# A chunked state-space layer and a gated feed-forward on one core: chunk states from high and low parts, low-rank factors folded into the last weights

## The chip, the core and the metric

One NeuronCore of a Trainium2 chip runs the whole program. The metric is the device time of one execution in microseconds, as the median of three runs; the profile is of one more execution.

## The reference

Two sequences of 512 tokens with 512 channels go through a Mamba2 layer and a gated feed-forward, each behind a layer norm and followed by one, with a residual. All data are fp32.

```python
x = x + layernorm(mamba2(layernorm(x)))          # 8192 inner channels, 128 heads of 64, 8 groups, chunks of 128
x = x + layernorm(ffn(layernorm(x)))             # 512 -> 1376 -> 512, rank 16
# mamba2: proj = x @ in_proj.T; gate, xBC, dt = split(proj); xBC = silu(conv4(xBC)); xs, B, C = split(xBC)
#   per head and chunk: cs = cumsum(dt * A)
#     Ydiag  = ((C B^T) * exp(cs_l - cs_s) * tril) @ (xs * dt)
#     states = einsum(B, exp(cs_end - cs), xs * dt);  carried from chunk to chunk by exp(cs_end)
#     Y = Ydiag + einsum(C, previous state, exp(cs)) + xs * D
#   y = Y * silu(gate); y = y * rsqrt(mean square of a group of 1024) * norm_w; out = y @ out_proj.T
# ffn: lin(x, w, a, b) = x @ w.T + 2 * (x @ a.T) @ b.T
#   g = silu(lin(x, w1, A1, B1)) * lin(x, w3, A3, B3);  out = lin(g, w2, A2, B2)
```

## The kernel before

**Numbers.** Most large products are made of three: a tensor is kept as a high part (a cast to fp32r) and a low part (the value less the high part, again fp32r), and `products3` adds high x high, low x high and high x low in one PSUM bank. ScalarE (ACT) makes the high parts of the weights (`high`, L569), GpSimd (POOL) the low parts (`low`, L445). A few products take plain fp32 operands, among them the states (L1316), which PE runs as two records each.

**Work.** A unit is one batch and one group of 16 heads (1024 channels), 16 units in all. The scan is a pipeline of steps t = 0 to 17: in step t unit u = t is projected and convolved, unit v = t - 1 is scanned, and unit w = t - 2 is gated, normalised and projected out. A step has four stages c = 0 to 3, one for each chunk of v. `step_slices` lists the weight slices of a stage: for c = 0 and 1 seven (three x slices and four gate slices in turn), for c = 2 and 3 two x slices. In steps with w even (even t) four out-projection slices come in as well in each of c = 0 and 1; ACT scales them (L584) and VectorE (DVE) makes their low parts (`out_low`, L864). At t = 1 the stages c = 0 and 1 have three slices, at t = 16 four and c = 2 and 3 none.

**Order.** Each engine has its own hand-written list (`step` of each engine) and waits on semaphores. On PE (L1342), for c < 2: after the second slice `y_half(v, c, 0)`, after the fourth `y_half(v, c, 1)` and `states(v, c)`, after the fifth the turns of x for chunk c + 1 (`turn_x`, L1288). DVE (L979) follows it: taps of the convolution (L857) or gating (L945) for each slice, y_half after the second and fourth, `state` after the fourth (L923), `with_dt` (x times dt, L892) and `scores` (L902) after the fifth. ACT starts each slice's convolution (`first_tap`, L627) or applies the gate's silu, then casts the slice four places ahead (L578), and makes the decay factors (L646, L654). POOL makes `xdec`, the decayed x (L482), and the low parts. SyncE (SP) loads the stream of slices into six raw buffers; each load waits until the low part of the slice six before is made.

**Banks.** Three PSUM banks (5, 6, 7) rotate in the order of `m_order` (L271): the product of an entry waits in `m_free` until the entry three places before has been read. The order has the two state halves of chunk c ahead of the two turned halves of chunk c + 1. Three others (0, 1, 2) rotate for the projections. Banks 3 and 4 hold Y.

**Feed-forward.** 11 tiles of 128 hidden channels for each batch. PE runs `up(b, o)` (24 products, and the low-rank terms B1, B3 from an aux slice), then `down(b, o - 1)` (12 products into banks 3 to 6, and two for the low-rank A2 into bank 7). At the end of a batch, bank 7 is copied by ACT (L841), split by DVE (L1203) and multiplied by B2 into the banks (L1502); `final` takes the layer norm's statistics from the banks, normalises, adds the residual on DVE (L1180), and SP stores. `lora_low(1)` is the second batch's A product, ahead of `down(0, 10)`.

## Time and profile before

| | us |
|---|---|
| median of three runs | 1921.78 (1913.68 to 1925.17) |
| the profiled execution | 1921.83 |
| its span in the profile | 1920.0 |
| PE busy | 1825.8 (95%) |
| DVE busy | 1361.3 (71%) |
| ACT busy | 1300.2 (68%) |
| POOL busy | 783.8 (41%) |
| mean granted TensorE clock | 0.984 of 2.4 GHz |

The span runs from the first to the last instruction of the profiled execution; 1.8 us of that execution lie outside it. PE's matmuls are pipelined: a record of 128x512 lasts 0.39 us while the next one starts 0.23 us after it, so sums of PE durations are not PE time, and starts are read instead. In a timeline a number in brackets is idle time of that engine ahead of the instruction, with what ended it.

### The profile page before, as it was taken

The page shows a single profiled execution, that of the slowest core. Times are in us where ns is not written, and L with a number is a line of the kernel's source. Part 1 is how long each engine was busy: PE and PEld are TensorE (multiplying, and loading weights), DVE is VectorE, ACT ScalarE, POOL GpSimd, SP SyncE. Part 2 cuts the span into 40 slices and gives each one's busy share as a digit, 9 for nine tenths or more (in the row PEclk, how much of TensorE's full clock was granted, in tenths as well). Part 3 has the DMA queues.
Part 4 walks back from the last instruction along what each step waited for, and adds up shares of the span by engine and source line. Part 5 has one row for each costly group of instructions (what it writes and reads, how often), then busy time and mean ns, then how long its engine had stood idle before and what let it go on. Part 6 is the DMA issues. An engine that isn't in the chain of part 4 may idle for free.

```text
span 1920.0 us, 28006 instructions
## 1 busy us (share of the span) xinstructions
PE 1825.8 (95%) x9936; PEld 1478.1 (77%) x9936; DVE 1361.3 (71%) x2124; ACT 1300.2 (68%) x2528; POOL 783.8 (41%) x632
## 2 busy tenths in 40 slices
PE   6788999999999999999999999999999999799897
PEld 5566888888878888888878787878787877678685
DVE  4578878787778777877888788777877876542312
ACT  3677868696868676867686768777876864243332
POOL 2132534353434343534344444434443443355452
PEclk9899999999999999999999999999999999899998
DMA  3435433343335333533352425242524253034341
GB/s 119 145 96 164 131 119 96 119 135 119 99 122 146 105 119 112 156 105 119 99 168 100 124 99 167 99 125 99 168 87 124 86 169 89 17 99 114 111 120 57
DMA packets 134250, 222.96 MB, mean 116 GB/s; under 512 B 11616, under 2 KB 65632, under 8 KB 125664
## 3 DMA queue, kind: packets, MB, share of 16 engines
q1 hardware_dynamic: 134112, 221.17, 36.9%
q8 instruction: 81, 1.33, 0.3%
q14 instruction: 57, 0.47, 0.1%
HBM read 215.88 MB, written 5.24 MB: 115 GB/s over the span
## 4 chain that ended last, share of the span: by engine, by line
PE 79%; ACT 11%; DVE 4%; issue 3%; POOL 2%; DMA 1%; SPq 0%; POOLq 0%; DVEq 0%; ACTq 0%
PE bank L1249 21%; PE bank L1251 20%; PE bank L1250 20%; PE bank L1306 5%; ACT pm L646 4%; PE bank L1316 4%; PE bank L1288 3%; PE bank L1298 3%; ACT sg L676 1%; ACT sw_h L578 1%; POOL yT_l L487 1%; ACT L632 1%; DMA raw<-w_stream 1%; PE bank L1274 1%; ACT x_ch L627 1%
## 5 line engine op out<-in xcount | busy, mean ns | idle before, releaser
L449 POOL TENSOR_TENSOR sw_l<-raw,sw_h 128x512 fp32r<-128x512 f32 x334 | 433.0, 1302 | 811.9 <-ACT sw_h L578 811.8
L1249 PE MATMUL bank<-xT_h,sw_h 128*128 128x512 f32 x1336 | 549.7, 411 | 7.5 <-DVE x_ch L945 3.9
L1251 PE MATMUL bank<-xT_l,sw_h 128*128 128x512 f32 x1336 | 526.0, 394 | 0.0
L1250 PE MATMUL bank<-xT_h,sw_l 128*128 128x512 f32 x1336 | 525.2, 393 | 0.0
L857 DVE SCALAR_TENSOR_TENSOR x_ch<-bank,cpar,x_ch 128x511 f32<-128x511 f32 (+2 forms) x384 | 287.1, 748 | 116.2 <-ACT x_ch L627 107.2
L646 ACT ACTIVATE pm<-pm,gs 128x128 f32<-128x128 f32 x1024 | 320.2, 394 | 0.0
L1249 PEld LDWEIGHTS bank<-xT_h,sw_h 128*128 128x128 f32 x1336 | 254.4, 190 | 71.2 <-issue 17.5
L1250 PEld LDWEIGHTS bank<-xT_h,sw_l 128*128 128x128 f32 x1336 | 254.8, 191 | 57.0 <-issue 7.4
L1251 PEld LDWEIGHTS bank<-xT_l,sw_h 128*128 128x128 f32 x1336 | 253.7, 190 | 55.5
L1249 PE MATMUL bank<-wo_h,yT_h 128*128 128x512 f32 x600 | 242.4, 404 | 13.0 <-POOL yT_l L487 13.0
L627 ACT ACTIVATE x_ch<-bank,cpar 128x512 f32<-128x512 f32 x128 | 99.2, 775 | 209.3 <-PE bank L1251 209.1
L1251 PE MATMUL bank<-wo_l,yT_h 128*128 128x512 f32 x600 | 235.9, 393 | 0.0
L1250 PE MATMUL bank<-wo_h,yT_l 128*128 128x512 f32 x600 | 235.7, 393 | 0.0
L487 POOL TENSOR_TENSOR yT_l<-x_ch,yT_h 128x512 fp32r<-128x512 f32 x128 | 164.8, 1303 | 143.9 <-ACT yT_h L667 142.9
L578 ACT CAST sw_h<-raw 128x512 fp32r<-128x512 f32 x334 | 201.8, 610 | 4.6 <-DMA raw<-w_stream 4.2
L902 DVE TENSOR_TENSOR pm<-pm,cb 128x1024 f32<-128x1024 f32 x128 | 151.4, 1224 | 0.0
L1249 PEld LDWEIGHTS bank<-wo_h,yT_h 128*128 128x128 f32 x600 | 113.7, 190 | 41.4 <-issue 19.6
L1306 PE MATMUL bank<-pm,xdt 128*64 128x128 f32 x2048 | 140.2, 279 | 5.5 <-DVE x_ch L920 2.1
L945 DVE TENSOR_TENSOR x_ch<-bank,x_ch 128x512 f32<-128x512 f32 x128 | 88.1, 689 | 67.4 <-ACT bank L636 66.7
L1251 PEld LDWEIGHTS bank<-wo_l,yT_h 128*128 128x128 f32 x600 | 113.8, 190 | 24.9
L1306 PEld LDWEIGHTS bank<-pm,xdt 128*64 128x64 f32 x2048 | 109.5, 137 | 28.6 <-issue 17.7
L1250 PEld LDWEIGHTS bank<-wo_h,yT_l 128*128 128x128 f32 x600 | 114.0, 190 | 22.0
(116 smaller groups left out, 2546.5 us busy)
## 6 DMA issues: line engine op xcount, KB each, us to landing
raw<-w_stream SPq DMA_DIRECT2D x352, 256.0 KB, 4.8
pm<-css SPq DMA_DIRECT2D x64, 1024.0 KB, 4.8
ebc<-ecs SPq DMA_DIRECT2D x96, 256.0 KB, 4.4
raw<-f_stream SPq DMA_DIRECT2D x92, 256.0 KB, 2.9
acc<-x_in SPq DMA_DIRECT2D x8, 256.0 KB, 4.8
gsd<-acc SPq DMA_DIRECT2D x2, 1024.0 KB, 4.9
gs<-gsd SPq DMA_DIRECT2D x16, 128.0 KB, 4.7
x_ch<-x_in SPq DMA_DIRECT2D x8, 256.0 KB, 6.0
```

Source lines behind the costliest of these rows:

```text
L449: pool.tensor_tensor(sw_l[:, d, :], src, sw_h[:, d, :].bitcast(fp32), ALU.subtract).then_inc(s_lo, 1)
L487: pool.tensor_tensor(yT_l[:, d, :, :], x_ch[:, w % 3, 4 * h:4 * h + 4, tok(c)], yT_h[:, d, :, :].bitcast(fp32), ALU.subtract).then_inc(s_y ...
L578: act.copy(sw_h[:, SLOT[what], :], src).then_inc(s_hi, 1)
L627: act.activation(conv_of(u, k), xp_bank(("x", u, k))[:], ACT.Identity, bias=cpar[:, d, 5 * k + 4:5 * k + 5], scale=cpar[:, d, 5 * k + 3:5 ...
L646: last = act.activation(pm[:, d, h, :], pm[:, d, h, :], ACT.Relu, bias=gs[:, u % 2, R_CS + c, h:h + 1], scale=-1.0)
L857: dve.scalar_tensor_tensor(dst[:, sh:], src[:, 0:SEQ - sh], cpar[:, d, w:w + 1], dst[:, sh:], op0=ALU.mult, op1=ALU.add).then_inc(s_tap, 1)
L902: dve.tensor_tensor(part, part, cb[:, c:c + 1, :].to_broadcast([P, HH, CHUNK]), ALU.mult).then_inc(s_pm, 1)
L945: dve.tensor_tensor(dst, xp_bank(("gate", w, k))[:], dst, ALU.mult).then_inc(s_yg, 1)
L1249: pe.matmul(to, lh, rh, start=first, stop=False)
L1250: pe.matmul(to, ll, rh, start=False, stop=False)
L1251: return pe.matmul(to, lh, rl, start=False, stop=last)
L1306: mm = pe.matmul(YD[j * HD:(j + 1) * HD, tok(n // 2)], xdt[:, head * HD:(head + 1) * HD], pm[:, pair(u, c) % 2, head, :], start=True, stop ...
```

## The change

**States.** For c = 0 and 1 the state product is made of three fp32r products. ACT casts `xdec` into the first two of the three buffers of yT_h (`decayed_high`), POOL puts the rest into yT_l (`decayed_low`); the turned B is kept as high and low parts for these two chunks (`keep_b` on ACT, `low_b` on DVE) and as plain fp32 for the third. c = 2 stays as it was. `decayed` moves to POOL's first slice, `states` and `state` move behind the sixth slice of a stage, and in the bank order the turned x of chunk c + 1 now stands ahead of the states of chunk c. `y_high` of c = 0 waits for the states of the next unit's chunk 1. The head rows lie in ebc, so that the first growth load waits for the step sizes.

**Feed-forward.** The low-rank term of w2 is added to w2 itself: PE makes A2^T x B2 of a tile (`f_low2`), DVE adds twice that to the raw w2 slice (`with_low_rank`), and then ACT and POOL split it. The two products with A2 in `down`, the bank 7 chain and the products with B2 at the end go. w2 comes one tile later in the stream, B2 once at the start; ACT takes aux of the next tile ahead of `hidden`. `final` starts its statistics bank by bank, and two of the second batch's residual adds go to POOL.

```diff
...
         for o in range(OT):
-            every += [("w1", b, o), ("w3", b, o), ("aux", b, o), ("w2", b, o)]
+            every += [("w1", b, o), ("w3", b, o), ("aux", b, o)]
+            if (b, o) == (0, 0):
+                every.append(("B2", b, o))
+            if o:
+                every.append(("w2", b, o - 1))
         if b + 1 < BATCH:
             every.append(("A", b + 1, 0))
-        every.append(("B2", b, 0))
+        every.append(("w2", b, OT - 1))
     return every
...
                     if v is not None and c + 1 < NC:
+                        order += [("xt", v, c + 1, 0), ("xt", v, c + 1, 1)] if ahead(c + 1) else []
                         order += [("st", v, c, 0), ("st", v, c, 1)]
-                        order += [("xt", v, c + 1, 0), ("xt", v, c + 1, 1)] if ahead(c + 1) else []
...
+        def in_parts(c):
+
+            return c < 2
+
+        def parts_of(t):
+            return t[:, 0:2, :, :].rearrange("p a k n -> p (a k n)")
+
         def sets(b):
...
+            def decayed_low(u, c):
+                pool.wait_ge(s_xhi, n_xhi[u, c])
+                pool.tensor_tensor(parts_of(yT_l), xdec[:], parts_of(yT_h).bitcast(fp32), ALU.subtract).then_inc(s_xlo, 1)
...
                         advance(ahead_of(s))
+                        if n == 0 and v is not None:
+                            decayed(v, c)
                         if n == 1 and v is not None:
-                            decayed(v, c)
+                            decayed_low(v, c)
...
-                    advance(("w2", b, o))
+                    advance(("aux", b, o))
+                    if o:
+                        advance(("w2", b, o - 1))
                     if b == 0 and o == 2:
                         norm_scale(("attn", 1))
                     if b == 0 and o == 4:
                         norm_scale(("mid", 1))
-                advance(("B2", b, 0))
-                pool.wait_ge(s_lo, n_lo["B2", b, 0])
+                advance(("w2", b, OT - 1))
             norm_scale(("fin", 1))
+            for j in range(2):
+                pool.wait_ge(s_nrm, NC + j + 1)
+                pool.tensor_tensor(acc[:, 1, j, :], x_ch[:, 2, j, :], acc[:, 1, j, :], ALU.add).then_inc(s_finp, 1)
 
...
+                    elif kind == "aux":
+                        d = aux_at(a, k)
+                        if n_tile[a, k] > 2:
+                            act.wait_ge(f_low2, n_tile[a, k] - 2)
...
+                        d = w2_at(a, k)
+                        act.wait_ge(f_w2, n_tile[a, k])
+                        if n_tile[a, k] > 2:
+                            act.wait_ge(f_down, NC * (n_tile[a, k] - 2))
...
-                act.copy(b_tok[:], m_bank(("btr", u))[:]).then_inc(s_btk, 1)
+                act.copy(b_tok_h[:], m_bank(("btr", u))[:, 0:2 * CHUNK])
+                act.copy(b_tok[:], m_bank(("btr", u))[:, tok(2)]).then_inc(s_btk, 1)
+
+            def decayed_high(u, c):
+                act.wait_ge(s_xdec, n_xdec[u, c])
+                if c == 0 and u >= 2:
+                    act.wait_ge(s_oh, n_oh[u - 2, NC - 1, 1])
+                if c:
+                    act.wait_ge(s_smm, n_smm[u, 0, 1])
+                act.copy(parts_of(yT_h), xdec[:]).then_inc(s_xhi, 1)
 
...
+                if w + 1 < NU and c == 0:
+                    act.wait_ge(s_smm, n_smm[w + 1, 1, 1])
...
+                    if n == 1 and v is not None and in_parts(c):
+                        decayed_high(v, c)
...
-                advance(("w2", b, 0))
+                advance(("aux", b, 0))
+                if b == 0:
+                    advance(("B2", 0, 0))
                 for o in range(OT):
                     if o + 1 < OT:
-                        advance(("w3", b, o + 1))
+                        advance(("aux", b, o + 1))
                     hidden(b, o)
-                    if o + 1 < OT:
-                        advance(("w2", b, o + 1))
+                    if o + 1 == OT and b + 1 < BATCH:
+                        advance(("A", b + 1, 0))
+                        low_high(b + 1)
+                    advance(("w2", b, o))
                     if b == 0 and o == T_MID1:
                         for kt in range(KT):
                             token_high(("mid", 1), kt, xp_bank(("T", 1, kt)))
-                advance(("B2", b, 0))
-                if b + 1 < BATCH:
-                    low_high(b + 1)
-                act.wait_ge(f_down, OT * (b + 1))
-                act.activation(wo_h[:, S2, :], bank[7][:], ACT.Copy, scale=2.0).then_inc(f_s2h, 1)
 
...
+            def low_b(u):
+                dve.wait_ge(s_btk, u + 1)
+                if u:
+                    dve.wait_ge(s_smm, n_smm[u - 1, 1, 1])
+                dve.tensor_tensor(b_tok_l[:], m_bank(("btr", u))[:, 0:2 * CHUNK], b_tok_h[:].bitcast(fp32), ALU.subtract).then_inc(s_btl, 1)
...
+                        if seen == 1 and v is not None and c == 0:
+                            low_b(v)
                         if seen == 2 and v is not None:
                             y_half(v, c, 0)
                         if seen == min(4, len(ring)) and v is not None:
                             y_half(v, c, 1)
-                            state(v, c)
                         if seen == min(5, len(ring)) and v is not None:
                             with_dt(v, c + 1)
                             scores(v, c + 1)
+                        if seen == min(6, len(ring)) and v is not None:
+                            state(v, c)
...
+            def with_low_rank(b, o):
+
+                n = n_tile[b, o]
+                at = PLACE["w2", b, o]
+                dve.wait_ge(f_low2, n)
+                dve.wait_ge(s_raw[at % RAW], 16 * (at // RAW + 1))
+                w2 = raw[:, at % RAW, :]
+                dve.scalar_tensor_tensor(w2, bank[7][:], 2.0, w2, op0=ALU.mult, op1=ALU.add).then_inc(f_w2, 1)
...
                 dve.tensor_tensor(sg[:, 1, :], xp_bank(("w3", b, o))[:], sg[:, 0, :], ALU.mult).then_inc(f_g, 1)
+                with_low_rank(b, o)
...
+            def final_source(b):
+                def of(j):
+                    dve.wait_ge(f_down, NC * (n_tile[b, OT - 1] - 1) + j + 1)
+                    return bank[3 + j][:]
+                return of
+
             def final(b):
-                dve.wait_ge(f_end, b + 1)
-                stats(("fin", b), lambda j: bank[3 + j][:])
...
-                for j in range(NC):
+                for j in range(2 * b, NC):
...
             def states(u, c):
-                pe.wait_ge(s_xdec, n_xdec[u, c])
+                if in_parts(c):
+                    pe.wait_ge(s_xlo, n_xhi[u, c])
+                else:
+                    pe.wait_ge(s_xdec, n_xdec[u, c])
                 if c == 0:
-                    pe.wait_ge(s_btk, u + 1)
+                    pe.wait_ge(s_btl, u + 1)
                 for h in range(2):
+                    half = slice(h * HALF, (h + 1) * HALF)
+                    to = m_bank(("st", u, c, h))[:]
                     m_free(("st", u, c, h))
-                    pe.matmul(m_bank(("st", u, c, h))[:], b_tok[:, tok(c)], xdec[:, h * HALF:(h + 1) * HALF], start=True, stop=True).then_inc(s_smm, 1)
+                    if in_parts(c):
+                        mm = products3(to, (b_tok_h[:, tok(c)], b_tok_l[:, tok(c)]), (parts_of(yT_h)[:, half], parts_of(yT_l)[:, half]), True, True)
+                    else:
+                        mm = pe.matmul(to, b_tok[:], xdec[:, half], start=True, stop=True)
+                    mm.then_inc(s_smm, 1)
 
...
                         if seen == min(4, len(ring)) and v is not None:
                             y_half(v, c, 1)
-                            states(v, c)
                         if seen == min(5, len(ring)) and v is not None:
                             turn_x(v, c + 1, 0)
                             turn_x(v, c + 1, 1)
+                        if seen == min(6, len(ring)) and v is not None:
+                            states(v, c)
...
+                n = n_tile[b, o]
+                if n == 1:
+                    pe.wait_ge(s_lo, n_lo["B2", 0, 0])
+                    pe.wait_ge(s_acc, n_acc[NU - 1, 2])
+                else:
+                    pe.wait_ge(f_w2, n - 1)
+                pe.matmul(bank[7][:], wo_h[:, aux_at(b, o), AUX_A2:AUX_A2 + P], wo_h[:, B2S, :], start=True, stop=True).then_inc(f_low2, 1)
...
-                    products3(bank[3 + j][:], (yT_h[:, y, j, :], yT_l[:, y, j, :]), (wo_h[:, d, :], wo_l[:, d, :]), o == 0, False)
-                a2 = wo_h[:, AUX(o), AUX_A2:AUX_A2 + P]
-                pe.matmul(bank[7][:], a2, yT_h[:, y, :, :].rearrange("p a n -> p (a n)"), start=o == 0, stop=False)
-                pe.matmul(bank[7][:], a2, yT_l[:, y, :, :].rearrange("p a n -> p (a n)"), start=False, stop=o == OT - 1).then_inc(f_down, 1)
+                    products3(bank[3 + j][:], (yT_h[:, y, j, :], yT_l[:, y, j, :]), (wo_h[:, d, :], wo_l[:, d, :]),
+                              o == 0, o == OT - 1).then_inc(f_down, 1)
...
-                pe.wait_ge(f_s2l, b + 1)
-                pe.wait_ge(s_lo, n_lo["B2", b, 0])
-                for j in range(NC):
-                    mm = pe.matmul(bank[3 + j][:], wo_h[:, S2, tok(j)], wo_h[:, B2S, :], start=False, stop=True)
-                mm.then_inc(f_end, 1)
...
```


## Rows read from the trace of the kernel before

**Rows 1.** Page, part 4: the chain that ended last, by engine.

```profile
PE 79%; ACT 11%; DVE 4%; issue 3%; POOL 2%; DMA 1%; SPq 0%; POOLq 0%; DVEq 0%; ACTq 0%
```

**Rows 2.** Groups of PE by line, shapes apart: count, busy us, mean ns, idle before.

```profile
L1316 PE MATMUL bank<-xdec,b_tok 128*128 128x512 f32 x192 | 95.2, 618 | 0.0
```

**Rows 3.** Timeline of PE, an even step, c = 0: start, us, line, count.

```profile
769.83 1.98 PE L1316 MATMUL bank<-xdec,b_tok 128*128 128x512 f32 x4
...
771.88 0.39 PE L1250 MATMUL bank<-xT_h,sw_l 128*128 128x512 f32 x1
...
774.42 1.03 PE L1288 MATMUL bank<-cf,x_ch 128*128 128x128 f32 x8
775.21 0.48 PE L1249 MATMUL bank<-xT_h,sw_h 128*128 128x512 f32 x1
775.52 0.39 PE L1250 MATMUL bank<-xT_h,sw_l 128*128 128x512 f32 x1
...
778.04 0.39 PE L1249 MATMUL bank<-xT_h,sw_h 128*128 128x512 f32 x1
```

**Rows 4.** Timeline of ACT: first taps of an even step, one of an odd.

```profile
759.51 0.78 ACT L627 ACTIVATE b_ch<-bank,cpar 128x512 f32<-128x512 f32 x1 [7.97 <-PE bank L1251]
...
774.62 0.78 ACT L627 ACTIVATE x_ch<-bank,cpar 128x512 f32<-128x512 f32 x1 [1.03 <-PE bank L1251]
...
872.53 0.78 ACT L627 ACTIVATE x_ch<-bank,cpar 128x512 f32<-128x512 f32 x1 [3.24 <-PE bank L1251]
```

**Rows 5.** Timeline of DVE behind them: taps, out_low, with_dt; odd step's with_dt.

```profile
775.43 2.32 DVE L857 SCALAR_TENSOR_TENSOR x_ch<-bank,cpar,x_ch 128x511 f32<-128x511 f32 x3 [0.52 <-ACT x_ch L627]
777.66 0.78 DVE L864 SCALAR_TENSOR_TENSOR wo_l<-raw,cpar,wo_h 128x512 fp32r<-128x512 f32 x1
778.36 1.27 DVE L892 TENSOR_TENSOR xdt<-bank,gs 128x512 f32<-128x512 f32 x2
...
875.57 1.28 DVE L892 TENSOR_TENSOR xdt<-bank,gs 128x512 f32<-128x512 f32 x2
```

**Rows 6.** Groups of ACT and POOL by line: operations nearest to the added ones.

```profile
L654 ACT ACTIVATE pm<-pm 128x1024 f32<-128x1024 f32 x128 | 128.6, 1053 | 0.7
...
L449 POOL TENSOR_TENSOR sw_l<-raw,sw_h 128x512 fp32r<-128x512 f32 x334 | 433.0, 1302 | 811.9 <-ACT sw_h L578 811.8
...
L482 POOL TENSOR_TENSOR xdec<-xdt,gs 128x1024 f32<-128x1024 f32 x48 | 92.4, 1926 | 0.0
```

**Rows 7.** Two waits of PE, and stretches behind them (7th column of these: clock).

```profile
167.03 0.66 PE L1288 MATMUL bank<-cf,x_ch 128*128 128x128 f32 x4 [2.11 <-DVE cb L879]
168.00:173.00 5.00, 5.00 (x17) 3.98 (x16) 2.82 (x4) 0.95 (x2) 0.00 (x0) 0.67 0.64 243
...
1557.24 0.66 PE L1288 MATMUL bank<-cf,x_ch 128*128 128x128 f32 x4 [1.71 <-DVE st L938]
1553.00:1560.00 7.00, 5.29 (x26) 3.56 (x23) 6.33 (x12) 6.95 (x14) 2.95 (x2) 1.00 0.78 234
```

**Rows 8.** Timeline at t = 16: PE's first y_half of c = 2, DVE's scores.

```profile
1578.58 1.92 PE L1298 MATMUL bank<-c_ch,st 128*128 128x128 f32 x8
...
1579.43 3.43 DVE L902 TENSOR_TENSOR pm<-pm,cb 128x1024 f32<-128x1024 f32 x2
```

**Rows 9.** Timeline of PE over the seam of the batches, and its clock.

```profile
1784.37 0.39 PE L1249 MATMUL bank<-wo_h,yT_h 128*128 128x512 f32 x1
...
1810.65 0.80 PE L1465 MATMUL bank<-wo_h 128*128 128x512 f32 x1 [3.97 <-POOL wo_h L464]
...
1816.70 0.39 PE L1249 MATMUL bank<-wo_h,yT_h 128*128 128x512 f32 x1
...
1810.00:1817.00 7.00, 6.35 (x16) 5.01 (x17) 0.00 (x0) 1.96 (x4) 4.27 (x5) 0.53 0.89 300
```

**Rows 10.** Timeline at the end: down of the last tile but one, last adds.

```profile
1898.33 0.39 PE L1249 MATMUL bank<-wo_h,yT_h 128*128 128x512 f32 x1
...
1914.83 2.48 DVE L1180 TENSOR_TENSOR acc<-x_ch,acc 128x512 f32<-128x512 f32 x4
```

More of the change, by code:

```diff
@@ L140, in build @@
         ssum = sb("ssum", [P, 2, CHUNK])
-        hrow = sb("hrow", [P, 2, NH])
+        hrow = ebc[:, 0:2, :]
         cpar = sb("cpar", [P, 2, PAR])
@@ L427, in store @@
                 for j in range(NC):
-                    sp.wait_ge(s_fin, NC * b + j + 1)
+                    if b and j < 2:
+                        sp.wait_ge(s_finp, j + 1)
+                    else:
+                        sp.wait_ge(s_fin, j + 1 if b == 0 else NC + j - 1)
                     sp.dma_start(out[b, j * P:(j + 1) * P, :], acc[:, b, j, :]).then_inc(s_out, 16)
@@ L1200, in _ @@
                     low_low(b + 1)
-                dve.wait_ge(f_s2h, b + 1)
-                part = wo_h[64:96, S2, :]
-                dve.scalar_tensor_tensor(part, bank[7][64:96, :], 2.0, part.bitcast(fp32),
-                                         op0=ALU.mult, op1=ALU.subtract).then_inc(f_s2l, 1)
                 final(b)
@@ L1570 @@
                 f_stream[at + 2][32 * part + row:32 * part + row + RANK, aux:aux + n] = b_low[w][rows].T
-        for part in range(4):
-            f_stream[at + 2][0:n, AUX_A2 + 32 * part:AUX_A2 + 32 * part + RANK] = a2[:, rows].T
+        for part in range(3):
+            f_stream[at + 2][32 * part:32 * part + RANK, AUX_A2:AUX_A2 + n] = a2[:, rows]
         f_stream[at + 3][0:n] = w2[:, rows].T
-    for part in range(4):
+    for part in range(3):
         f_stream[-1][32 * part:32 * part + RANK] = np.asarray(L0_ffn_lora_B2).T
```

57 lines of the change are left out of this document (29 added, 28 removed).

## Prediction

> **What bounds the kernel now.** I read the chain of waits first. TensorE (PE) holds 79% of it, and the releasers behind it are small [rows 1]. So a microsecond of PE work or of PE waiting is a microsecond of time, and work on other engines costs nothing until PE waits for it. Then I read the groups: the state products are 192 records for 96 matmuls, two records each, because both operands are plain fp32 [rows 2]. Then the timelines of one scan step (a step is one t; c is its quarter): an even t also loads the out-projection slices on ScalarE (ACT) and VectorE (DVE), an odd t does not. From t = 2 to 15 the steps repeat; edges and feed-forward are read on their own.
>
> **One state pair, before and after.** A pair (two halves of a chunk) starts at 769.83, and the second matmul of the next projection at 771.88; 0.31 of that is the ramp seen at 775.21 to 775.52, so a pair costs 1.74 us [rows 3]. Products of high and low parts run at (778.04 - 775.52) / 11 = 0.229 us each [rows 3]. Six take 1.37 us. Saved: 0.37 us a pair, for c = 0 and 1 only; c = 2 keeps plain fp32. 14 steps x 2 x 0.37 = **-10.4 us**.
>
> **The wait that the new order puts in.** The bank order now has the turned x of chunk c+1 ahead of the state banks. Three banks rotate, so the second state half of c = 0 takes the bank of the first turned half of chunk 1, and PE waits there for DVE's with_dt(v, 1). That runs at the fifth slice; the states follow the sixth. Even t, c = 0: PE leaves the scan products at 769.83; fifth slice with its ramp 2.83 (775.21 to 778.04), to 772.66; turns 0.79 (774.42 to 775.21), to 773.45; sixth slice 2.83, to 776.28; first state half 0.69, to **776.97** [rows 3]. The other side: ACT starts the first tap of the fifth slice at 774.62, after waiting 1.03 for PE, so it was free at 773.59, and before that it had no wait since 759.51 [rows 4]. PE is now earlier, but ACT gets a cast of 128x1024, 1.05 us by the nearest row [rows 6], and is free at about 774.6, the same moment. DVE then does three taps, an out_low and the first half of with_dt, ready at 778.36 + 0.64 = **779.0** [rows 5]. PE waits 2.0 us. Seven even steps: **+14.3 us**. The bounds are 0 (ACT much faster) and 3 us a step (the cast and POOL's queue both in the way). In an odd step ACT waits 3.24 us for PE, so the chain follows PE: from 872.53 to 875.57 + 0.64 it is 3.7 us, and PE has 0.79 + 2.83 + 0.69 = 4.3 us of its own work to do, of which ACT's start takes 0.2 (774.42 to 774.62) [rows 3, 4, 5]: no wait, by 0.4. For c = 1 ACT is ahead in both kinds of step and the same 4.3 us covers it.
>
> **The clock.** A wait of 2.11 us was followed by a granted clock of 0.67 over 5 us, which costs 5 x 0.33 = 1.65 us; a wait of 1.71 us left the clock at 1.00 [rows 7]. The two levels are 2.4 and 1.2 GHz. The new waits of 2.0 lie between. I take three of seven as followed by the lower level: **+5.0 us**; ends 0 and 7 x 1.65 = 11.6.
>
> **What else moves in the scan.** Each of 32 chunks gets a cast on ACT (1.05) and a subtraction of 128x1024 on GpSimd (POOL), between 1.9 (a product of that size) and 2.6 (twice 1.30) [rows 6]; I take 2.4, nearest to the same operation. Behind them stand the next slices' casts and low parts, which are made four slices (some 11 us) ahead of PE, so this cover is wide; were it gone each would cost up to 1 and 2.4 us. The states come three slices later than these parts. DVE gets low_b, 256 columns (0.3 to 0.64, the latter being one half of with_dt [rows 5]), in a stretch where it waits for ACT anyway; ACT's copy of B in two parts costs what the one did, within 0.1. The state update now follows with_dt and the scores; PE needs it only after two or three slices (8 us) in a steady step. The head rows in ebc's place and the wait of SP on the step sizes cost nothing: both lie in the first stage, before the first growth load.
>
> While POOL worked, two score products of DVE with both inputs in SBUF took 3.43 us [rows 8]. The Trainium skill's SBUF — State Buffer (Who interferes with whom) says that a DVE instruction with two SBUF inputs and a GpSimd instruction reading SBUF block each other, whichever starts first holding the port. By that rule the new subtractions can push out_low and the scores back by up to 2.4 us; in an even c = 0 the time in which the state update stood is now free and takes 1.3 of it, so the sum would grow by at most 7 x 1.1 = 8 us. I leave it out of the sum.
>
> **First and last step of the scan.** At t = 16 there are no x slices: after c = 1 nothing stands between PE and the next y_half, which started at 1578.58 [rows 8]. The state that it needs now comes behind with_dt (1.3) and the scores (3.43) [rows 5, 8]: +4.7 us. In c = 0 a wait of 1.71 for the old bank [rows 7] becomes one of 3.3 for with_dt: +1.6, less the 0.4 saved. **+6.0 us**; bounds +2 (scores not disturbed) and +9 (the clock falls twice). At t = 1 the ring is three slices, waits of one kind take the place of another: **+1**, between -3 and +3.
>
> **Feed-forward.** Each of 22 tiles has two low-rank products fewer and one more: 20 on the path x 0.229 = **-4.6 us**. The new chain behind it is up, silu, product, with_low_rank, cast of w2, POOL's low part, then down. It is five steps of 0.6 to 1.3, some 4.3 us, and PE has down of the tile before and the next up in between, 38 matmuls or 8.7 us: covered, and with_low_rank fits where DVE waited for ACT's cast.
> Seam of the batches: from down(0,9) at 1784.37 to down(1,0) at 1816.70, 32.3 us, with a wait of 3.97 for the aux low part and a granted clock of 0.53 over the 7 us from then on [rows 9]. After: 90 matmuls x 0.229 = 20.6; the wait for A's low part, 1.2; down(0,10) now waits for w2, which ACT casts only after low_high(1): two ACT steps of 0.6, POOL 1.3 and gaps, 2.7; one fall of the clock behind it, 1.65; ramps 0.35. Together 26.5: **-5.8 us**. The aux cast is now ahead of hidden(1,0), and so the 3.97 goes; next late is that w2. Bounds -7.5 (clock kept) and -2.
> End: from down(1,9) at 1898.33 to the last add at 1914.83 + 2.48 = 1917.31 is 19.0 us [rows 10]. After: low2 and down(1,9) 2.95, wait for w2's low part 1.35, down(1,10) 2.8 to 7.1, the last bank's statistics 0.9, aggregates, POOL's power and gaps to 9.95, four normalisations to 12.9, two adds on DVE to 14.2. POOL's two adds (1.3 each [rows 6]) begin at 10.7 and end at 13.3. Saved: **-4.8 us**; bounds -3 and -6. The product with S2, its two parts and their waits are gone.
>
> **Sum.** -10.4 + 14.3 + 5.0 + 6.0 + 1.0 - 4.6 - 5.8 - 4.8 = +0.7 us on the profiled execution's 1921.83, which equals the median of 1921.78 within 0.1. Forecast: **1922.5 us**, no change. The own range of this case is 1912 to 1933.
>
> **Rivals.**
> 1. The states' wait does not show. With ACT a little faster, or with_dt ready before PE, the even steps cost nothing: -14.3 - 5.0, and two of the six at t = 16: 1922.5 - 22.3 = 1900. For it: the margin in odd steps is there, and ACT waited 1.03 for PE just before. Against: that 1.03 is what the added cast eats. Chance 0.15.
> 2. Slower: the clock. Every even wait is 2 us or more and is followed by the lower level, at times for as long as the one at 1810.65, whose lower level lasted through most of the next 7 us [rows 9]. Seven single falls: 1922.5 - 5.0 + 11.6 = 1929; all twice as long: 1941. It decides once waits pass the point between 1.71 and 2.11 us [rows 7]. For it: the wait is of that size, and port collisions only lengthen it. Against: it needs every one of them. Chance 0.15, with 1933 as its time.
> 3. The feed-forward gives nothing back at seam and end (the chain behind w2 is longer than the cover, or SP's loads arrive late): 1922.5 + 10.6 = 1933. For it: four engines in series. Against: 4.3 us against 8.7. Chance 0.10.
> The forecast has 0.60.
>
> **How the numbers follow.** This kernel's measurement tells about 1% (19 us) from no change. Faster by more: most of rival 1 and little else, 0.15. Slower by more: the tail of rivals 2 and 3, 0.06. Within: 0.79. The range goes from rival 1 to near the worst of rival 2: 1899 to 1938.
>
> **What would show it.** In the profile after: a wait of some 2 us before the state products at c = 0 of every second step, released by DVE's xdt line, and none in the odd ones; 64 of the 192 plain fp32 state records left; even steps longer than before by 1.3 (more where the clock falls) and odd ones shorter by 0.7; a longer wait ahead of y_half at t = 16; no 3.97 wait in the seam but one of 2.7 before down(0,10); 14 us instead of 19 at the end. It is wrong if PE shows no wait in even steps (then 1900), or if every even step shows the lower clock behind its wait (then above 1929).

## The result, and the profile after

The changed kernel takes 1910.55 us (median of 12 runs, 1906.50 to 1913.97) against 1920.47 of the kernel before (12 runs, 1913.68 to 1925.17). The ratio is 0.995, with a 95% interval of 0.9938 to 0.9962: 9.9 us faster. The forecast was no change, +0.7 us, so the time lies inside the wide range given (1899 to 1938) but 1.5 us below the case's own 1912 to 1933, and it moved in a direction that was not forecast. The profiled execution took 1908.39 us, its span 1906.6, at a mean granted clock of 0.983 (before 1921.83, 1920.0 and 0.984).

First the state products in PE's timeline of an even step, t = 4 (the forecast read t = 8 of the kernel before [rows 3]; the even steps are alike):

```profile
382.65 0.39 PE L1317 MATMUL bank<-xT_l,sw_h 128*128 128x512 f32 x1
382.88 0.39 PE L1315 MATMUL bank<-yT_h,b_tok_h 128*128 128x512 f32 x1
383.11 0.39 PE L1316 MATMUL bank<-yT_h,b_tok_l 128*128 128x512 f32 x1
383.33 0.39 PE L1317 MATMUL bank<-yT_l,b_tok_h 128*128 128x512 f32 x1
385.40 0.50 PE L1315 MATMUL bank<-yT_h,b_tok_h 128*128 128x512 f32 x1 [1.68 <-DVE xdt L944]
385.74 0.40 PE L1316 MATMUL bank<-yT_h,b_tok_l 128*128 128x512 f32 x1
```

The second half waits for DVE's with_dt (L944), as forecast. There are seven such waits, the first at 189.13 and the last at 1367.16, all between 1.68 and 1.69, and none in an odd step. From one start to the next it is 2.07 us where 0.23 is usual, 1.84 more, and the restart takes another 0.11 (385.40 to 385.74 is 0.34): 1.95 us lost. The number in brackets is smaller, since it counts from the end of the last product (383.33 + 0.39 = 383.72). That difference matters below.

Of the plain fp32 records (192 before [rows 2]) 64 are left. The first line names the columns:

```profile
engine op xcount: duration ns min/median/max, first and last start us, forms
L1390 PE MATMUL bank<-xdec,b_tok x64: 592/592/697, 141.8 to 1597.8; 128*128 128x512 f32 x64
```

The same products of the output projection wait a short moment for POOL once in every step, and so are a ruler for its length:

```profile
355.26 0.47 PE L1315 MATMUL bank<-wo_h,yT_h 128*128 128x512 f32 x1 [0.49 <-POOL yT_l L514]
...
454.41 0.47 PE L1315 MATMUL bank<-wo_h,yT_h 128*128 128x512 f32 x1 [0.49 <-POOL yT_l L514]
...
551.60 0.47 PE L1315 MATMUL bank<-wo_h,yT_h 128*128 128x512 f32 x1 [0.49 <-POOL yT_l L514]
```

An even step takes 99.15 us, an odd one 97.19; before, both took 97.9:

```profile
357.02 0.47 PE L1249 MATMUL bank<-wo_h,yT_h 128*128 128x512 f32 x1 [0.47 <-POOL yT_l L487]
...
454.94 0.47 PE L1249 MATMUL bank<-wo_h,yT_h 128*128 128x512 f32 x1 [0.47 <-POOL yT_l L487]
...
552.86 0.47 PE L1249 MATMUL bank<-wo_h,yT_h 128*128 128x512 f32 x1 [0.48 <-POOL yT_l L487]
```

That is +1.26 and -0.73 per step, which are the forecast's own terms (+1.3 and -0.7).

The clock is not as forecast. Windows of 4 us from two of the new waits on; the number before the last two is the granted clock:

```profile
189.00:193.00 4.00, 3.87 (x17) 3.22 (x18) 3.59 (x6) 3.97 (x6) 0.00 (x0) 1.00 0.98 232
385.00:389.00 4.00, 3.60 (x16) 2.96 (x17) 3.60 (x5) 3.97 (x5) 0.00 (x0) 1.00 0.96 272
```

Full speed, 2.4 GHz, behind these and behind the five others; the forecast had the lower level (1.2 GHz) behind three of seven. The step without x slices (t = 16), where the forecast had +6.0:

```profile
1559.50 0.50 PE L1315 MATMUL bank<-yT_h,b_tok_h 128*128 128x512 f32 x1 [2.94 <-DVE xdt L944]
...
1578.64 0.50 PE L1315 MATMUL bank<-yT_h,b_tok_h 128*128 128x512 f32 x1 [1.50 <-DVE xdt L944]
1585.03 2.07 PE L1364 MATMUL bank<-c_ch,st 128*128 128x128 f32 x8 [5.41 <-DVE st L986]
...
1645.39 0.50 PE L1315 MATMUL bank<-xT_h,sw_h 128*128 128x512 f32 x1 [3.94 <-DVE x_ch L997]
```

From the ruler's row at 1533.32 to the row at 1645.39 it is 112.07 us; in the kernel before the same two rows are 107.40 apart, +4.7 net in these two profiles:

```profile
1531.97 0.47 PE L1249 MATMUL bank<-wo_h,yT_h 128*128 128x512 f32 x1 [0.48 <-POOL yT_l L487]
...
1639.37 0.79 PE L1249 MATMUL bank<-xT_h,sw_h 128*128 128x512 f32 x1 [3.94 <-DVE x_ch L945]
```

Then the feed-forward, whose seam stands in [rows 9] and whose end in [rows 10]:

```profile
1785.46 0.39 PE L1315 MATMUL bank<-wo_h,yT_h 128*128 128x512 f32 x1
...
1789.42 0.47 PE L1315 MATMUL bank<-xT_h,sw_h 128*128 128x512 f32 x1 [1.08 <-POOL sw_l L473]
...
1795.05 0.47 PE L1315 MATMUL bank<-wo_h,yT_h 128*128 128x512 f32 x1 [2.63 <-POOL wo_l L478]
...
1810.16 0.47 PE L1315 MATMUL bank<-wo_h,yT_h 128*128 128x512 f32 x1
...
1889.60 0.39 PE L1549 MATMUL bank<-wo_h 128*128 128x512 f32 x1
...
1893.90 0.47 PE L1315 MATMUL bank<-wo_h,yT_h 128*128 128x512 f32 x1 [1.20 <-POOL wo_l L478]
```

```profile
1902.26 1.64 DVE L1250 TENSOR_TENSOR acc<-x_ch,acc 128x512 f32<-128x512 f32 x2
```

The seam, from down(0,9) to down(1,0), is 24.7 us against 32.3; the wait of 3.97 is gone, and the wait for w2 ahead of down(0,10) is there with 2.63 (forecast 2.7). The end, from the low-rank product ahead of down(1,9) at 1889.60 to 1902.26 + 1.64 = 1903.90, is 14.3 us against 19.0.

### The profile page after: what moved, and what is told of

Same layout as the page of the kernel before. It is cut to its first block, busy times and chain, and to the rows that moved or that the text cites. A ratio compares the mean times of both kernels' runs of the same rounds, so it can differ in the third digit from the quotient of the medians.

```text
span 1906.6 us, 28249 instructions
## 1 busy us (share of the span) xinstructions
PE 1805.0 (95%) x9970; PEld 1479.4 (78%) x9970; DVE 1402.9 (74%) x2158; ACT 1331.7 (70%) x2573; POOL 883.6 (46%) x643
## 3 DMA queue, kind: packets, MB, share of 16 engines
q8 instruction: 81, 1.33, 0.3%
## 4 chain that ended last, share of the span: by engine, by line
PE 73%; ACT 15%; DVE 5%; issue 4%; POOL 2%; DMA 1%; SPq 0%; DVEq 0%; ACTq 0%; POOLq 0%
PE bank L1315 21%; PE bank L1317 19%; PE bank L1316 19%; ACT pm L680 6%; PE bank L1372 4%; PE bank L1364 3%; PE bank L1354 2%; ACT sw_h L611 2%; PE bank L1390 2%; ACT sg L721 1%; ACT L666 1%; POOL yT_l L514 1%; DVE x_ch L903 1%; ACT x_ch L661 1%; ACT wo_h L617 1%
## 5 line engine op out<-in xcount | busy, mean ns | idle before, releaser
L473 POOL TENSOR_TENSOR sw_l<-raw,sw_h 128x512 fp32r<-128x512 f32 x334 | 449.4, 1351 | 697.2 <-ACT sw_h L611 697.0
L1315 PE MATMUL bank<-xT_h,sw_h 128*128 128x512 f32 x1336 | 539.3, 404 | 7.4 <-DVE x_ch L997 3.9
L1003 DVE TENSOR_REDUCE ssum<-sg 128x128 f32<-128x1024 f32 x64 | 126.5, 1976 | 5.6 <-ACT sg L721 5.6
L1316 PEld LDWEIGHTS bank<-wo_h,yT_l 128*128 128x128 f32 x600 | 113.6, 189 | 21.8
```

Of the source, the lines that this page charges most:

```text
L473: pool.tensor_tensor(sw_l[:, d, :], src, sw_h[:, d, :].bitcast(fp32), ALU.subtract).then_inc(s_lo, 1)
L1003: dve.tensor_reduce(ssum[:, c % 2, :], sg[:].rearrange("p h (k n) -> p n (h k)", k=4), AX.X, ALU.add).then_inc(s_red, 1)
L1315: pe.matmul(to, lh, rh, start=first, stop=False)
L1316: pe.matmul(to, ll, rh, start=False, stop=False)
```

## The experiments

Eleven kernels ran. Each ratio is to the kernel before, run on the same chip beside it. What is said of a run against the changed kernel is a difference of two such ratios, each known to 0.001 to 0.002 (2 to 4 us), so a difference of 3 us is not clear of noise by the times alone; step lengths from the profiles tell more.

**One half of the change at a time.** E1 is the changed kernel with its scan put back; E2 the kernel before with the scan of the change (b_tok in parts, the new order, decayed_high, decayed_low, low_b, the head rows in ebc). Of E1 the step on PE; m_order and DVE go the same way, and the cast, the subtraction and low_b are out:

```diff
                         y_half(v, c, 1)
+                        states(v, c)
                     if seen == min(5, len(ring)) and v is not None:
                         turn_x(v, c + 1, 0)
                         turn_x(v, c + 1, 1)
-                    if seen == min(6, len(ring)) and v is not None:
-                        states(v, c)
```

> The feed-forward of the change on the scan of before. Theory A (the two halves of the change are separable; in the profiled runs the stretch from the last y add of the scan to the end went from 280.6 to 261.2 us): 19.4 us less than before, a median near 1901. Rival B (the forecast's own sum for the feed-forward, 15.2 us; the rest was the lower clock of the two profiled runs, which fell elsewhere): 1905.3. Rival C (the feed-forward gives back what the scan's states took, by arriving with other engines further behind): less than 12 us. In the trace: no wait of 3.97 in the seam, one of about 2.6 ahead of down(0,10), a last wait of 1.2.

> The scan of the change with the feed-forward of before. Theory A (read from the traces: seven pairs of steps +0.5 each, t=1 +0.2, t=16 +4.7, no lower clock behind any of the seven new waits): 8.5 us more than before, a median near 1929. Rival B (the forecast's own sum for the scan): +15.9, 1936. Rival C (the states in parts gain outright and only the profiled run hid it): no more than +3, 1923.5. In the trace: seven waits of 1.7 before the state products of even steps, none in odd ones.

E1: 1904.58 us, 0.9909 (0.9892 to 0.9925), 16 to 17.5 us less. E2: 1926.54 us, 1.0027 (1.0018 to 1.0037), 5 to 6 us more. The two add up to the change within their intervals: 1.0027 x 0.9909 = 0.9936, where the change itself has 0.995. E1 lies between its theories (A 19.4, B 15.2), and its interval holds both. So the feed-forward gave about what the forecast had (15.2), and the scan cost 5 to 6 where the forecast had 15.9. That puts the miss into the scan. E2's interval (+3.5 to +7.1) also lies below theory A's 8.5, which had come from two single executions; what single executions add is, among other things, the clock at t = 16: between the two rows shown for it the lower level held 3.7 us in the profile before, 6.8 after, 18 in E2's own profile and 0.8 in E6's.

**The clock and the size of a wait.** E4 repeats one out-projection low part on DVE just before with_dt in even steps, as often as a table by t says; in E10 that table holds 1 seven times. Each ran once.

```diff
+            EXTRA = {2: 1, 4: 2, 6: 3, 8: 0, 10: 1, 12: 2, 14: 3}
...
-            def out_low(what):
+            def out_low(what, more=0):
...
+                for _ in range(more):
+                    if twice[0]:
+                        dve.wait_ge(s_more, twice[0])
+                    dve.scalar_tensor_tensor(wo_l[:, k, :], raw[:, n % RAW, :], cpar[:, g % 2, PAR_NW + k:PAR_NW + k + 1],
+                                             wo_h[:, k, :].bitcast(fp32), op0=ALU.mult, op1=ALU.subtract).then_inc(s_more, 1)
+                    twice[0] += 1
...
-                        advance(ahead_of(s))
+                        advance(ahead_of(s), EXTRA.get(t, 0) if c == 0 and seen == 4 else 0)
```

> As the changed kernel, but in even steps t = 2, 4, 6, 8, 10, 12, 14 DVE repeats the low part of one out-projection slice 1, 2, 3, 0, 1, 2, 3 times just before with_dt of chunk 1, each about 0.8 us, so that the waits before the states grow to about 2.5, 3.3, 4.1, 1.7, 2.5, 3.3 and 4.1 us. Theory A (the forecast's: a wait from about 2 us on is followed by the lower granted clock, the size of the wait decides): six lower stretches of 3.4 or 6.8 us, each behind a lengthened wait, none behind that of t = 8; 12 x 0.8 + 6 x 1.7 = 20 us more. Rival B (the size of the wait alone does not decide; what PE did before it does): some of the longest waits stay without one, or as many as before; 10 to 13 us more.

> As the changed kernel, with one low part repeated in each of the seven even steps, so that all seven waits are 2.5 us. Theory A (a wait of that size is followed by the lower clock, whatever came before): seven lower stretches, 7 x 0.8 + 7 x 1.7 = 17 us more than the changed kernel. Rival B (the size decides only in part: in the run with lengthened waits one of two waits of 2.47 was followed by it, none of two of 3.25, both of 4.04): one to four of seven, 7 to 12 us more.

In E4 the waits came out at 2.47, 3.25, 4.04, 1.68, 2.47, 3.25 and 4.04. The windows behind six of them:

```profile
188.00:192.00 4.00, 4.00 (x11) 3.19 (x12) 4.00 (x6) 3.44 (x5) 0.45 (x1) 0.61 1.08 261
387.00:391.00 4.00, 3.70 (x16) 3.09 (x17) 4.00 (x6) 3.02 (x5) 0.88 (x1) 1.00 1.12 214
586.00:590.00 4.00, 4.00 (x12) 3.15 (x13) 4.00 (x5) 1.90 (x4) 1.92 (x1) 0.63 0.79 189
981.00:985.00 4.00, 3.98 (x17) 3.29 (x18) 4.00 (x5) 3.72 (x6) 0.38 (x1) 1.00 1.11 254
1179.00:1183.00 4.00, 4.00 (x18) 3.30 (x19) 4.00 (x5) 2.99 (x5) 1.22 (x1) 1.00 0.95 229
1377.00:1381.00 4.00, 3.37 (x8) 2.71 (x9) 4.00 (x6) 2.57 (x4) 1.34 (x1) 0.50 1.10 210
```

The lower level goes with the first 2.47 and both of 4.04 (in some it begins while PE still waits), not with the second 2.47 and neither of 3.25. In E10 all seven waits are 2.46 to 2.48, and the lower level follows those of t = 4, 8 and 12 only; here two neighbours:

```profile
388.00:392.00 4.00, 3.90 (x11) 3.11 (x12) 4.00 (x6) 3.59 (x5) 0.30 (x1) 0.60 1.11 280
586.00:590.00 4.00, 3.32 (x15) 2.74 (x16) 4.00 (x6) 3.97 (x6) 0.00 (x0) 1.00 0.95 239
```

Theory A falls in both runs, and B's counts hold: three of six and three of seven. E4 took 1923.92 us and E10 1925.79, by the kernel before on their chips some 13 us more than the changed kernel each: the top of B's 10 to 13 in E4, above its 7 to 12 in E10, with one execution each. B's reason, what PE did before the wait, is not shown: the even steps of E10 are alike, and three of seven fell. E10 also prices a fall: its even steps take 99.95 to 99.97 us without one and 101.40 to 101.53 with one, so 1.5 us, near the 1.65 that the forecast took. Counted over the profiles of both kernels and of all runs, by the number in the brackets, at these places:

| wait shown | where | how many | followed by the lower clock |
|---|---|---|---|
| 1.68 to 1.69 | even steps (after, E2, E6, E11, one in E4) | 29 | 0 |
| 2.10 to 2.11 | first turned x of t = 2 [rows 7] | 13 | 5 |
| 2.46 to 2.48 | even steps of E4, E10 | 9 | 4 |
| 2.63 | seam, ahead of down(0,10) | 9 | 4 |
| 3.25 | even steps of E4 | 2 | 0 |
| 4.04 | even steps of E4 | 2 | 2 |
| 2.94 | states of c = 0 at t = 16 (after, E2 to E5, E10, E11) | 7 | 6 |
| 2.63 | last wait for yT_l before the feed-forward (1671.03 after) | 13 | 12 |

The last two rows show that the size of a wait does not decide alone: 2.63 was followed by the lower level in 12 of 13 profiles there and in four of nine at the seam. Nor is 1.7 us a safe bound outside the even steps. In E9 the lower level came right behind a wait of 1.53, from full speed before it, and at t = 1 behind one of 1.59 (E3) and one of 1.78 (E5), each with a second wait of 0.71 close behind:

```profile
1581.09 0.47 PE L1322 MATMUL bank<-wo_h,yT_h 128*128 128x512 f32 x1 [1.53 <-POOL yT_l L516]
1581.00:1585.00 4.00, 3.91 (x11) 3.09 (x12) 3.06 (x4) 1.53 (x3) 4.00 (x3) 0.59 0.91 249
```

E7 has the same row with 1.57 and kept its clock. What decides between two such cases is not shown.

**Taking the wait away.** E3 turns x and runs with_dt after the fourth slice instead of the fifth; E5 leaves them and makes the states and their update follow the seventh slice. On PE, E3 and then E5 (DVE goes with it; in E3 its scores stay behind the fifth slice):

```diff
                         y_half(v, c, 1)
-                    if seen == min(5, len(ring)) and v is not None:
                         turn_x(v, c + 1, 0)
                         turn_x(v, c + 1, 1)
```

```diff
-                    if seen == min(6, len(ring)) and v is not None:
+                    if seen == min(7, len(ring)) and v is not None:
```

> As the changed kernel, but the turned x of chunk c+1 and DVE's with_dt follow the fourth slice instead of the fifth, so the first half of with_dt has one slice more before PE comes to the second state half. Theory A (the price of an even wait is the 2.0 us from start to start): all seven gone, 14 us less than the changed kernel, a median near 1897, 0.9875 of before; even steps as long as odd ones, 97.2. Rival B (ACT and DVE are so far behind in even steps that the wait only moves to the next place): 0 to 5 us less. Rival C (DVE now waits for the turn itself, so that everything behind it in odd steps is late): slower than the changed kernel.

> As the changed kernel, but the state products (PE) and the state update (DVE) follow the seventh slice instead of the sixth; nothing on DVE comes earlier, so its scores keep their place. Theory A (the seven waits are a matter of order alone; the run with earlier turns gained only 7 us because DVE's scores then waited 1.10 for ACT's Exp, twice in a step, and PE paid 0.6 for the late sums in every step): all seven waits gone, even steps as long as odd ones at 97.2, 14 us less than the changed kernel, a median near 1897, 0.9875 of before. Rival B (DVE has no slack left in even steps, whatever the order): a new wait of 0.6 or more ahead of the sums of squares, 4 to 8 us less. Rival C (the state update is now too late for the first growth products of the next chunk): a wait ahead of them in every step.

E3: 1903.67 us, 0.9907 (0.9891 to 0.9923), about 8 us less than the changed kernel: between A and B. All seven waits are gone, but every step, odd ones too, now takes 97.8 to 97.9. On PE and on DVE of E3, in an odd step:

```profile
526.49 0.58 PE L1398 MATMUL bank<-cf,ssum 128*128 128x2 f32 x4 [0.60 <-DVE ssum L1003]
```

```profile
480.98 2.36 DVE L954 TENSOR_TENSOR pm<-pm,cb 128x1024 f32<-128x1024 f32 x2 [1.10 <-ACT pm L688]
...
506.50 2.36 DVE L954 TENSOR_TENSOR pm<-pm,cb 128x1024 f32<-128x1024 f32 x2 [1.10 <-ACT pm L688]
```

with_dt used to fill the time in which DVE's scores would wait for ACT's Exp. Taken from there, the scores wait 1.10, DVE comes later to the sums, and PE pays 0.6 and a restart in each step. In even steps the scores wait less, 0.39 and 0.88, and PE's 0.6 is there too. Moving work of DVE forward left a hole behind it.

E5 moves nothing forward: 1899.88 us, 0.9896 (0.9879 to 0.9914), about 10 less than the changed kernel. Odd steps keep their 97.17; even ones take 97.87, because DVE's state update is now a little late (rival C, by a little):

```profile
390.89 1.16 PE L1364 MATMUL bank<-c_ch,st 128*128 128x128 f32 x8 [0.41 <-DVE st L990]
```

By the times E5's lead over E3 is not clear of noise; by the step lengths it is 0.6 us a pair of steps. The waits' price shows from the other side: 99.15 - 97.87 = 1.28 a step in E5, and with the 0.41 and its restart gone, 1.98 (E9).

**The products alone.** E8 keeps every order of the change and makes the states of chunks 0 and 1 plain fp32 again, without the cast, POOL's subtraction and low_b.

```diff
-            mm = products3(to, (b_tok_h[:, tok(c)], b_tok_l[:, tok(c)]), (parts_of(yT_h)[:, half], parts_of(yT_l)[:, half]), True, True)
+            mm = pe.matmul(to, b_tok[:, tok(c)], xdec[:, half], start=True, stop=True)
```

> As the changed kernel in every order, but the states of chunks 0 and 1 are plain fp32 products again, without the cast on ACT, the subtraction on POOL and the parts of B. Theory A (a pair in parts saves 0.37, and ACT's cast lengthens the even wait by up to the 0.45 that DVE waits for ACT ahead of the fifth slice's taps): odd steps 97.9 instead of 97.2, even ones 99.3, in all 6 us more than the changed kernel, the even wait 1.2 to 1.5. Rival B (the cast and the subtraction are hidden, only the products count): 28 x 0.37 = 10 us more, the even wait 1.5. Rival C (the cast and the subtraction cost more than the products save): faster than the changed kernel.

E8: 1913.28 us, 0.9966 (0.9955 to 0.9978), some 3 us more than the changed kernel, though the two intervals touch (the change has 0.9938 to 0.9962). Odd steps take 98.0 (+0.8 with the plain products), even ones 98.86 (-0.3), together +0.5 a pair. The even wait is

```profile
382.31 1.12 PE L1373 MATMUL bank<-xdec,b_tok 128*128 128x512 f32 x2 [0.62 <-DVE xdt L935]
```

0.62 instead of 1.68. The chain to it on DVE, first the changed kernel (t = 4, 355.26 on the ruler), then E8 (353.05), says why:

```profile
375.45 2.32 DVE L903 SCALAR_TENSOR_TENSOR c_ch<-bank,cpar,c_ch 128x511 f32<-128x511 f32 x3 [1.51 <-ACT c_ch L661]
377.68 1.33 DVE L910 SCALAR_TENSOR_TENSOR wo_l<-raw,cpar,wo_h 128x512 fp32r<-128x512 f32 x1
...
384.67 1.28 DVE L944 TENSOR_TENSOR xdt<-bank,gs 128x512 f32<-128x512 f32 x2
```

```profile
372.34 2.32 DVE L894 SCALAR_TENSOR_TENSOR c_ch<-bank,cpar,c_ch 128x511 f32<-128x511 f32 x3 [0.57 <-ACT c_ch L657]
374.58 0.77 DVE L901 SCALAR_TENSOR_TENSOR wo_l<-raw,cpar,wo_h 128x512 fp32r<-128x512 f32 x1
...
381.58 1.27 DVE L935 TENSOR_TENSOR xdt<-bank,gs 128x512 f32<-128x512 f32 x2
```

DVE waits 1.51 for ACT's first tap of c_ch instead of 0.57, and reaches with_dt 29.41 us behind the ruler instead of 28.53: 0.88 of the even wait is ACT's cast (1.04 us in the changed kernel's timeline, right ahead of that first tap). The other 0.18 between 1.68 and 0.62 is PE's, which comes that much later with a plain first half. Neither A nor B had the size: the products save 0.8 in an odd step, and in an even step the cast takes back more than they save.

One row there answers to the rule that the forecast left out of its sum. The low part (L910) took 1.33 us in the changed kernel, and 1.33 or 1.34 at this place in all seven even steps, against 0.77 in E8. In the changed kernel POOL was in the middle of this, with both inputs in SBUF, and the two overlap by 0.79 us; in E8 only the last 0.2 of such an instruction did:

```profile
377.17 1.30 POOL L473 TENSOR_TENSOR sw_l<-raw,sw_h 128x512 fp32r<-128x512 f32 x1
```

The low part is 0.56 us longer and costs nothing, since DVE waits another 0.45 for ACT a few instructions later (at 381.75). The Trainium skill's SBUF — State Buffer (Who interferes with whom) says that a DVE instruction with two SBUF inputs contends with a GpSimd instruction that reads SBUF. The rows agree; of the 8 us at most that the forecast worked out for it, nothing came.

**The step without x slices, the seam, and all orders together.** E6 gives t = 16 its old order. E7 is E5 and E6 together, and casts w2 of tile (0,10) ahead of the high part of A's product. E9 is E7 with DVE's state update at c = 0 ahead of the seventh slice's out_low. E6 on PE (m_order and DVE likewise), E7 on ACT, E9 on DVE:

```diff
+                            if u is None:
+                                states(v, c)
```

```diff
                     if o + 1 == OT and b + 1 < BATCH:
                         advance(("A", b + 1, 0))
-                        low_high(b + 1)
                     advance(("w2", b, o))
+                    if o + 1 == OT and b + 1 < BATCH:
+                        low_high(b + 1)
```

```diff
                         gated(w, s[2])
+                    seen += 1
+                    if seen == 7 and c == 0 and v is not None and u is not None:
+                        state(v, c)
                     advance(ahead_of(s))
-                    seen += 1
```

> As the changed kernel, but at t = 16 alone (the step without x slices) the states and their update keep the place they had before: ahead of the turned x and of with_dt. Theory A (the 5.41 ahead of the growth products and the 2.94 and 1.50 ahead of the states are what t = 16 costs, 4.7 us net): 5 us less than the changed kernel, a median near 1905.5; the wait ahead of the growth products goes. Rival B (the parts need POOL and ACT, so the states so early wait for the low part instead): 0 to 3 us less, with a wait for POOL in place of DVE's.

> Both of the above together, and in the feed-forward ACT casts w2 of tile (0,10) ahead of the high part of A's product instead of behind it. Theory A (the three are separate places on PE's path): 14 + 5 + 1.2 = 20 us less than the changed kernel, a median near 1890, 0.984 of before; the wait of 2.63 ahead of down(0,10) becomes 1.4 or less. Rival B (DVE's load sets the pace of the scan as well): 10 us less, 1900.

> As the run with all three orders changed, but at c = 0 the state update on DVE comes ahead of the low part of the seventh slice's out-projection weights instead of behind it. Theory A (in even steps the growth products wait 0.41 plus a restart, and one out_low is 0.75): that wait goes, even steps 97.2 like the odd ones, 4.7 us less than that run, a median near 1889.5, 0.984 of before. Rival B (DVE only reaches the next place late): the wait moves to DVE's next product, 0 to 2 us less.

E6: 1904.53 us, 0.9922 (0.9905 to 0.9939), some 5 less than the changed kernel, as A had it. The 5.41 is gone; the price of having the parts so early is 1.03:

```profile
1553.51 0.50 PE L1319 MATMUL bank<-yT_h,b_tok_h 128*128 128x512 f32 x1 [1.03 <-POOL yT_l L511]
1557.42 0.66 PE L1358 MATMUL bank<-cf,x_ch 128*128 128x128 f32 x4 [1.82 <-DVE st L992]
```

E7: 1894.14 us, 0.9864 (0.9845 to 0.9884), 16 less than the changed kernel and not the 20 of A; what is short of it is for the most part E5's 0.41 and its restart, seven times. Ahead of down(0,10) there is no wait left, one of 0.89 stands ahead of down(1,0), and from the row that waits 1.08 to the one that waits 1.20 it is 102.8 us instead of 104.5.

E9: 1888.03 us, 0.9827 (0.9812 to 0.9841). By the ruler all steps from t = 3 to 15 take 97.15 to 97.19, the 0.41 is gone and no other wait came. That is 7 us less than E7 by the ratios, where the steps account for 4.7; the two intervals leave that open. It beats both kernels: 33 to 34 us less than before, about 23 less than the changed one.

**The end.** E11 gives the last two adds back to DVE; SP's stores wait for DVE accordingly.

```diff
-            for j in range(2):
-                pool.wait_ge(s_nrm, NC + j + 1)
-                pool.tensor_tensor(acc[:, 1, j, :], x_ch[:, 2, j, :], acc[:, 1, j, :], ALU.add).then_inc(s_finp, 1)
...
-                for j in range(2 * b, NC):
+                for j in range(NC):
```

> As the changed kernel, but the last two adds that POOL took over are back on DVE, so DVE makes four at the end. Theory A (a step of the forecast: the last add of DVE ends 2 x 0.6 later and POOL's two no longer overlap it): 0.5 to 1.2 us more than the changed kernel at the end of the profile, nothing that the times can tell. Rival B (POOL's two adds, 2.48 us from 1900.26, were themselves slowed by DVE, and DVE's by them): no difference at all, or less.

E11: 1913.14 us, 0.9958 (0.9942 to 0.9973), not to be told from the changed kernel. In its profile the last add ends at 1902.60 + 2.48 = 1905.08 and the low-rank product ahead of down(1,9) starts at 1889.95: 15.1 us instead of 14.3. Theory A, 0.8 us, by one profile of each.

```profile
1902.60 2.48 DVE L1244 TENSOR_TENSOR acc<-x_ch,acc 128x512 f32<-128x512 f32 x4
```

## Why the prediction missed

By its own steps, in its order:

- **The state pairs (-10.4).** Right as a term of PE: 0.73 less in each odd step; E8 has 0.8. In an even step the saving is there too, but inside a step whose length DVE sets.
- **The new wait (+14.3).** Place, releaser and number were right: seven, even steps and c = 0 alone, released by DVE's with_dt. The size came out by two errors that cancel: the forecast had 779.0 - 776.97 = 2.03 without a restart, and the rows show 1.84 and a restart of 0.11, 1.95 together. That the cast eats what slack ACT had, as the forecast said, is shown by E8: without it 0.88 us of the wait is gone.
- **The clock behind it (+5.0). This step failed.** The lower level followed none of the seven, and none of 29 in all runs with the same wait. The forecast put its wait of "2.0" between two single rows, 1.71 that kept the clock and 2.11 that did not [rows 7], and took three of seven. Its 2.0 was time lost, from start to start, while the rows' numbers are idle time from the end of a product: in their measure it was 2.03 - 0.39 + 0.23 = 1.87, and the rows came to show 1.68. But the unit is the smaller part of it. The same 2.11 was followed by the lower level in 5 of 13 profiles only, and 1.53 was in E9, so a chance cannot be read off the size between two single rows. What was shown is the share at this place, 0 of 29 at 1.68 and 4 of 9 at 2.47; why it is 0 stays open.
- **t = 16 (+6.0).** Mechanism right; E6, with the old order there, gains some 5 us. The size is +4.7 between the two profiles shown, which is a lucky pair: the same two rows are 113.6 to 115.5 apart in six other profiles with this order (E2, E3, E4, E5, E10, E11) and 109.0 in E1 with the old one, so that the means are 114.2 and 108.2, and the difference 6.0. The time at the lower level goes with it, from 6.8 us in the changed kernel's profile to 18 in E2's. The 3.3 forecast for c = 0 came as 2.94, and 1.50 at c = 1.
- **t = 1 (+1).** +0.2: two waits for DVE of 1.23 and 1.33 took the place of older ones.
- **Feed-forward tiles (-4.6).** Right: a tile takes 8.84 us instead of 9.07.
- **The seam (-5.8). Mis-sized.** It gave 7.6, at the forecast's bound of -7.5, because the clock kept its full level behind the 2.63. The 1.65 booked for it is a matter of chance: it fell in four of nine profiles with that wait, so over many executions the term is about -6.9.
- **The end (-4.8).** 4.7.
- **Left out.** A wait of 0.99 for the first tile's low part went, and one for the turned tokens shrank from 1.18 to 0.53: -1.6 us that no term had.
- **Rival 1's sum.** Its 22.3 adds up to 21.3 (14.3 + 5.0 + 2.0), so its time was 1901; nothing hangs on it.

With the measured sizes: 7 x (1.26 - 0.73) = +3.7 for the steps, 4.7 and 0.2 for the edges, and -4.6, -7.6, -4.7, -1.6: -9.9 us. Against the forecast's +0.7 the difference is 10.6: 5.0 + 1.8 of it the clock, 1.3 and 0.8 the edges of the scan, 1.6 what was left out. That this sum meets the 9.9 of the medians is in part luck. The medians of E1 and E2 put the scan at 5 to 6 and the feed-forward at -16 to -17.5, so the scan's terms above (8.6, and nearly 10 with t = 16 at its mean) are 3 to 4 too large and the feed-forward's (-18.5) some 2 too large the other way; single profiles don't settle that, and this part of the account stays open.

The two profiled executions differ by more, 13.4 us. The changed kernel's was 2.4 us ahead before the scan's first states (86.73 against 89.18 at a wait of 3.40). And between the scan and the first feed-forward tiles the lower clock lasted longer in the kernel before (granted 0.69 over the 10 us from 1646.62, against 0.83 from 1652.65), which gives 1.3 more. What sets the start was not tried: the row of the 2.11 lies anywhere from 162.0 to 168.1 in the profiles of this study.

Rival 1 (the wait does not show) and rival 3 (nothing at seam and end) did not come. Rival 2, the clock behind every even wait, did not come at this wait and would have been right in part at a longer one: E10 shows three falls of 1.5 us at 2.48.

## What to carry to other kernels

Compare a wait with the trace's waits in the trace's own measure: idle time counts from the end of the last instruction, lost time from start to start, and here the two were 1.68 and 1.95. And do not price the clock behind a new wait by one row that fell and one that did not: the same wait at another place, or in another execution, went the other way. When a wait that a new order causes is known, it was cheaper here, by the step lengths, to move the waiting product one slice later (E5, E9) than to bring the awaited work forward (E3), since the work brought forward had been filling a hole on its own engine. And an edge step deserves its own order: the loop's order at t = 16, where no slice stands behind the states, cost some 5 us, which a few lines that tell this step apart took back.

## What the runs showed of the hardware

A PE wait of about 2.5 us is followed by the lower clock at some places of one execution and not at others: in E10 seven equal waits of 2.46 to 2.48 were followed by it alternately, and in E4 two of 3.25 kept the clock where one of 2.47 had lost it. The place counts as well as the size: 2.63 lost it in four of nine at the seam and in 12 of 13 at the last wait for yT_l, 2.94 in six of seven at t = 16, 1.68 in none of 29 in the even steps, and 1.53 in E9 did. So for such waits a forecast can give a share at its place (four of nine) and a price (1.5 us in E10), not a yes or no. And DVE's product with two inputs in SBUF took 1.33 us instead of 0.77 while POOL subtracted, with no effect on the end, since DVE waited for ACT soon after it.
